# Two mixture-of-experts dispatches: prefix sums by scans, ordering products in bfloat16, weights of the first two tiles loaded inside the dispatch

### What is the reference?

```python
# first mixture: top 1, relu, with biases
probs = softmax(x @ router_W + router_b)
top1 = argmax(probs, axis=-1)
h = relu(einsum('bsd,edf->besf', x, W1) + b1[:, None, :])
y = einsum('besf,efd->besd', h, W2) + b2[:, None, :]
out = einsum('bse,besd->bsd', one_hot(top1, 8) * probs, y)
# second mixture: top 2, gated
m, sel = top_k(x @ gate_w.T, 2)
for e in range(8):
    h = silu(x @ w1[e].T) * (x @ w3[e].T)
    out = out + wte[:, e:e+1] * (h @ w2[e].T)
```

### What was edited?

In both dispatches the prefix sums become two `tensor_tensor_scan` instructions; `fresh` is a vector of zeros and ones that restarts the sum for each expert. The masks `at_slot` and `in_tile` are bfloat16; since a token number up to 2047 isn't exact in bfloat16, it is split in a multiple of 128 and a rest (`token` has two columns), and each ordering product becomes two. Constant casts move to the start of the kernel. In the first dispatch the expert table is written right behind the sums, in the second between the masks of the two choices, where GpSimd multiplies the second choice's tile masks with the numbers. The weight tiles are allocated ahead of `dispatch`, and SyncE loads those of tiles 0 and 1 (with the biases in the first mixture) as soon as the table is written; `expert_tiles` only waits for them and loads from tile 2 on.

```diff
+    def load_first(sp, table, s):
+        e = sp.value_load(table[0:1, s + 2:s + 3], min_val=0, max_val=E - 1)
+        sp.dma_start(w["w1"][:, s, :, :], io[tag + "w1"][bass.ds(e, 1)]...).then_inc(w["first"][s], 16)
+        if gated:
+            sp.dma_start(w["w3"][:, s, :, :], io[tag + "w3"][bass.ds(e, 1)]...).then_inc(w["first"][s], 16)
+        elif s == 0:
+            sp.dma_start(w["b1"][:, :, :], io[tag + "b1"]).then_inc(w["first"][0], 16)
+            sp.dma_start(w["b2"][:, :, :], io[tag + "b2"]).then_inc(w["first"][0], 16)
+        sp.dma_start(w["w2"][:, s, :, :], io[tag + "w2"][bass.ds(e, 1)]...).then_inc(w["first"][s], 16)
...
 def dispatch(...)
+        def find_tiles(dve, c):
+            dve.tensor_tensor(in_tile[:, c, :, :], index..., tile..., ALU.is_equal).then_inc(tiles_known, 1)
+        def number_tiles(engine, c, done):
+            engine.wait_ge(tiles_known, c + 1)
+            engine.tensor_tensor(numbers[:, c, :, :, :],
+                                 in_tile[:, c, :, :].unsqueeze(2).to_broadcast([P, TT, 2, NT]),
+                                 token[:, :, :].unsqueeze(3).to_broadcast([P, TT, 2, NT]), ALU.mult).then_inc(done, 1)
+        @block.sync
+        def _(sp):
+            sp.wait_ge(table_made, 1)
+            load_first(sp, table, 0)
+            load_first(sp, table, 1)
...
-            step(dve.tensor_copy(belowb[:, :], below[:, :]))
-            step(dve.tensor_copy(onesb[:, :], consts["ones"][:, :]))
...
-            while n < TT:
-                step(dve.tensor_tensor(b[:, n:, :], a[:, n:, :], a[:, :TT - n, :], ALU.add))
-                step(dve.tensor_copy(b[:, :n, :], a[:, :n, :]))
-                a, b = b, (pre_a if b is pre_b else pre_b)
-                n *= 2
+            step(dve.tensor_tensor_scan(upto[:, :, :].rearrange("p e t -> p (e t)"), fresh[:, :],
+                                        cnt[:, :, :].rearrange("p e t -> p (e t)"), 0.0, ALU.mult, ALU.add))
...
-            while n < E:
-                step(dve.tensor_tensor(v[:, n:], u[:, n:], u[:, :E - n], ALU.add))
-                step(dve.tensor_copy(v[:, :n], u[:, :n]))
-                u, v = v, (end_a if v is end_b else end_b)
-                n *= 2
+            step(dve.tensor_tensor_scan(end[:, :], consts["ones"][:, 0:E], tiles[:, :], 0.0, ALU.mult, ALU.add))
+            def make_table():
...
+                dve.tensor_scalar(table[:, :], tabf[0:1, :], E - 1.0, None, ALU.min).then_inc(table_made, 1)
+            if K == 1:
+                make_table()
...
+            for c in range(K):
+                find_tiles(dve, c)
+            number_tiles(dve, 0, numbered0)
+            for c in range(K):
                 for t in range(0, TT, 4):
                     dve.tensor_tensor(at_slot[:, c, t:t + 4, :], ...)
+                if c == 0 and K == 2:
+                    make_table()
+            step(dve.tensor_copy(dest[:, :, :], destf[:, :, :]))
...
+        if K == 2:
+            @block.gpsimd
+            def _(pool):
+                number_tiles(pool, 1, numbered1)
...
-                    mm = pe.matmul(porder[:, 0:NT], at_slot[:, c, t, :], in_tile[:, c, t, :],
-                                   start=(c == 0 and t == 0), stop=(c == K - 1 and t == TT - 1))
+                    for n in range(2):
+                        mm = pe.matmul(porder[:, 0:NT], at_slot[:, c, t, :], numbers[:, c, t, n, :], ...)
...
 def expert_tiles(...)
-            every_tile(sp, load)
+            for s in range(2):
+                sp.wait_ge(weights["first"][s], weights["arrivals"][s])
+                sp.sem_inc(w_ready[s], 16 * NW)
+            with sp.Fori(1, NT // 2) as pair:
+                load(pair * 2, 0, pair)
+                load(pair * 2 + 1, 1, pair)
```

More of the change, by code:

```diff
@@ L1282, in shares1, with expert_weights, dispatch @@
     return scalar_work, vector_work
-def dispatch(nc, top, tag, hots, dest, table, NT, order, consts):
+def expert_weights(nc, ctx, tag, io, gated):
+    w = {"w1": ctx.enter_context(nc.sbuf_tensor(tag + "w1", [P, 2, DK, F], F32)),
+         "w2": ctx.enter_context(nc.sbuf_tensor(tag + "w2", [P, 2, FT, D], F32))}
+    if gated:
+        w["w3"] = ctx.enter_context(nc.sbuf_tensor(tag + "w3", [P, 2, DK, F], F32))
+    else:
+        w["b1"] = ctx.enter_context(nc.sbuf_tensor(tag + "b1", [P, E, FT], F32))
+        w["b2"] = ctx.enter_context(nc.sbuf_tensor(tag + "b2", [P, E, D], F32))
+    w["first"] = [nc.alloc_semaphore(name=tag + "first%d" % s) for s in range(2)]
+    w["arrivals"] = [16 * (3 if gated else 4), 16 * (3 if gated else 2)]
+    def load_first(sp, table, s):
+        e = sp.value_load(table[0:1, s + 2:s + 3], min_val=0, max_val=E - 1)
+        sp.dma_start(w["w1"][:, s, :, :], io[tag + "w1"][bass.ds(e, 1)].rearrange("e (k p) f -> p (e k) f", p=P)
+                     ).then_inc(w["first"][s], 16)
+        if gated:
+            sp.dma_start(w["w3"][:, s, :, :], io[tag + "w3"][bass.ds(e, 1)].rearrange("e (k p) f -> p (e k) f", p=P)
+                         ).then_inc(w["first"][s], 16)
+        elif s == 0:
+            sp.dma_start(w["b1"][:, :, :], io[tag + "b1"]).then_inc(w["first"][0], 16)
+            sp.dma_start(w["b2"][:, :, :], io[tag + "b2"]).then_inc(w["first"][0], 16)
+        sp.dma_start(w["w2"][:, s, :, :], io[tag + "w2"][bass.ds(e, 1)].rearrange("e (k p) d -> p (e k) d", p=P)
+                     ).then_inc(w["first"][s], 16)
+    return w, load_first
+def dispatch(nc, top, tag, hots, dest, table, NT, order, consts, load_first):
     with top.stage() as ctx:
@@ L1293, in dispatch @@
         K = len(hots)
-        thr, token, index, below = consts["thr"], consts["token"], consts["index"], consts["below"]
-        belowb, onesb, hotb = sb("belowb", [P, P], BF16), sb("onesb", [P, P], BF16), sb("hotb", [P, TT, E], BF16)
-        hot, cnt, pre_a, pre_b, pos, mine = (sb(n, [P, TT, E]) for n in ("hot", "cnt", "pre_a", "pre_b", "pos", "mine"))
+        thr, token, index, fresh = consts["thr"], consts["token"], consts["index"], consts["fresh"]
+        hotb = sb("hotb", [P, TT, E], BF16)
+        cnt, upto, pos, mine = (sb(n, [P, E, TT]) for n in ("cnt", "upto", "pos", "mine"))
         over = sb("over", [P, E, TT])
-        tiles, end_a, end_b, base = (sb(n, [P, E]) for n in ("tiles", "end_a", "end_b", "base"))
+        tiles, end, base = (sb(n, [P, E]) for n in ("tiles", "end", "base"))
         destf = sb("destf", [P, K, TT])
@@ L1302, in dispatch @@
         slot, tile, place = (sb(n, [P, K, TT]) for n in ("slot", "tile", "place"))
-        at_slot, in_tile = sb("at_slot", [P, K, TT, P]), sb("in_tile", [P, K, TT, NT])
+        at_slot = sb("at_slot", [P, K, TT, P], BF16)
+        in_tile, numbers = sb("in_tile", [P, K, TT, NT], BF16), sb("numbers", [P, K, TT, 2, NT], BF16)
         prank = ctx.enter_context(nc.psum_tensor(tag + "prank", [P, 512], F32))
@@ L1306, in dispatch, with turned @@
         porder = ctx.enter_context(nc.psum_tensor(tag + "porder", [P, 512], F32))
-        chain, counted, tiles_set, slots_set, ordered = (top.semaphore(tag + n) for n in (
-            "chain", "counted", "tiles_set", "slots_set", "ordered"))
+        hot_done, chain, counted, table_made, slots_known, tiles_known, numbered0, numbered1, slots_set, ordered = (
+            top.semaphore(tag + n) for n in (
+                "hot_done", "chain", "counted", "table_made", "slots_known", "tiles_known", "numbered0", "numbered1",
+                "slots_set", "ordered"))
         block = ctx.enter_context(nc.Block())
+        def turned(t):
+            return t.rearrange("p e t -> p t e")
+        def find_tiles(dve, c):
+            dve.tensor_tensor(in_tile[:, c, :, :], index[:, 0:NT].unsqueeze(1).to_broadcast([P, TT, NT]),
+                              tile[:, c, :].unsqueeze(2).to_broadcast([P, TT, NT]), ALU.is_equal).then_inc(tiles_known, 1)
+        def number_tiles(engine, c, done):
[8 more added lines that the diff above has]
+            load_first(sp, table, 1)
         @block.vector
@@ L1313, in _ @@
             step = chained(dve, chain)
-            step(dve.tensor_copy(belowb[:, :], below[:, :]))
-            step(dve.tensor_copy(onesb[:, :], consts["ones"][:, :]))
             if K == 2:
-                step(dve.tensor_tensor(hot[:, :, :], hots[0][:, :, :], hots[1][:, :, :], ALU.add))
+                dve.tensor_tensor(hotb[:, :, :], hots[0][:, :, :], hots[1][:, :, :], ALU.add).then_inc(hot_done, 1)
             else:
-                step(dve.tensor_copy(hot[:, :, :], hots[0][:, :, :]))
@@ L1331, in _ @@
-            step(dve.tensor_tensor(over[:, :, :], a[:, TT - 1, :].unsqueeze(2).to_broadcast([P, E, TT]),
+            step(dve.tensor_copy(turned(cnt[:, :, :]), pcnt[:, 0:TT * E].rearrange("p (t e) -> p t e", e=E)))
+            step(dve.tensor_tensor_scan(upto[:, :, :].rearrange("p e t -> p (e t)"), fresh[:, :],
+                                        cnt[:, :, :].rearrange("p e t -> p (e t)"), 0.0, ALU.mult, ALU.add))
```

(107 more changed lines are left out.)

9 lines of the change are left out of this document (1 added, 8 removed).

### What does the profiler show before the change?

One profiled execution on the slowest core, in us unless ns is written; L12 is line 12 of the kernel. 1 busy time (PEld: TensorE's weight loads), 2 busy tenths in 40 slices (PEclk: granted clock), 3 DMA queues, 4 the chain that ended last, 5 costly groups with the idle time before them and its releaser, 6 DMA issues. The chain is left out here.

```text
span 1792.5 us, 31733 instructions
## 1 busy us (share of the span) xinstructions
PE 1500.7 (84%) x11282; PEld 1309.9 (73%) x11282; DVE 837.9 (47%) x2340; ACT 526.2 (29%) x1298; POOL 414.7 (23%) x603
## 2 busy tenths in 40 slices
PE   2589996659996999999998389999999978985675
PEld 2356664558995788888887389999999976874564
DVE  4466663402222666666665511111111126875996
ACT  1133332112221554444543011111111112334553
POOL 2011010023322433444322000010000025640222
PEclk9699998579998999999999589999999999997888
DMA  4675520188141000000000162342347151100000
GB/s 103 109 107 84 80 37 1 47 280 290 61 129 39 18 2 19 19 19 14 6 8 13 56 233 103 110 164 98 107 151 276 52 153 53 60 13 1 12 12 24
DMA packets 94490, 141.81 MB, mean 79 GB/s; under 512 B 9952, under 2 KB 76896, under 8 KB 94256
## 3 DMA queue, kind: packets, MB, share of 16 engines
q1 hardware_dynamic: 76608, 106.31, 19.7%
q0 software_dynamic: 8848, 26.00, 6.5%
q10 hardware_dynamic: 8928, 8.13, 1.3%
HBM read 113.14 MB, written 14.42 MB: 71 GB/s over the span
## 5 line engine op out<-in xcount | busy, mean ns | idle before, releaser
L1502 PEld LDWEIGHTS f_ph<-f_xgT,f_w 128*128 128x128 f32 x3232 | 374.3, 194 | 29.8 <-issue 25.6
L1502 PE MATMUL f_ph<-f_xgT,f_w 128*128 128x128 f32 x3232 | 376.3, 277 | 23.2 <-DMA f_w<-in_f_w 21.2
L1512 PE MATMUL f_py<-f_w,f_hT 128*128 128x256 f32 x992 | 224.5, 379 | 0.0
L1512 PEld LDWEIGHTS f_py<-f_w,f_hT 128*128 128x128 f32 x992 | 183.5, 190 | 22.7 <-issue 0.2
L1472 POOL DMA_INDIRECT f_xg<-normed_x,order x62 | 59.5, 959 | 581.7 <-PE f_px L1491 480.1
L1576 DVE TENSOR_TENSOR f_hT<-f_ph,f_gate_o 128x512 f32<-128x512 f32 x78 | 53.9, 691 | 267.7 <-ACT f_gate_o L1538 267.7
L936 ACT ACTIVATE a_work<-a_ps,a_bias 128x128 f32<-128x128 f32 (+1 forms) x256 | 104.1, 419 | 171.7 <-issue 86.7
L1136 POOL TENSOR_TENSOR a_work<-a_work,a_recip 128x256 f32<-128x256 f32 (+1 forms) x128 | 103.2, 828 | 147.1 <-DVE a_recip L1055 146.0
L1538 ACT ACTIVATE f_gate_o<-f_ph 128x512 f32<-128x512 f32 x78 | 46.6, 597 | 295.2 <-PE f_ph L1502 295.1
L549 DVE CUSTOM_DVE_ANT_0 a_shut_s<-a_ps,a_neg 128x256 f32<-128x256 f32 x256 | 93.3, 420 | 45.3 <-PE a_ps L328 44.8
L488 ACT ACTIVATE a_pT<-a_ps 128x1024 f32<-128x1024 f32 x64 | 65.5, 1024 | 120.9 <-PE a_ps L328 120.9
(11 more groups left out here) (342 smaller groups left out, 2897.0 us busy)
## 6 DMA issues: line engine op xcount, KB each, us to landing
f_w<-in_f_w SPq DMA_DIRECT2D x70, 1024.0 KB, 7.4
sorted_y<-f_yg ACTq DMA_DIRECT2D x62, 128.0 KB, 1.7
a_qs<-a_part SPq DMA_DIRECT2D x48, 128.0 KB, 4.6
a_ks<-a_part POOLq DMA_DIRECT2D x48, 128.0 KB, 7.4
x<-in_x SPq DMA_DIRECT2D x1, 2048.0 KB, 9.3
a_ctxT<-in_ctxT SPq DMA_DIRECT2D x8, 256.0 KB, 10.7
a_mask<-in_mask SPq DMA_DIRECT2D x8, 256.0 KB, 9.0
a_maskT<-in_maskT SPq DMA_DIRECT2D x8, 256.0 KB, 9.8
```

The source lines that it names most:

```text
L1502: mm = pe.matmul(ph[:, q, n, f * P:(f + 1) * P], w[:, s, k, (q * FQ + f) * P:(q * FQ + f + 1) * P], xgT[:, s, k, :], start=(k == 0), stop= ...
L1512: mm = pe.matmul(py[:, s, 0:D], hT[:, s, f, :], w2[:, s, f, :], start=(f == 0), stop=(f == FT - 1))
```

### How fast was the old version?

| | before |
|---|---|
| median of 3 runs | 1794.24 us (1791.37 to 1795.37) |
| profiled execution: its time, its span | 1794.38 us, 1792.5 us |
| PE busy | 1500.7 us (84%) |
| DVE busy | 837.9 us (47%) |
| ACT busy | 526.2 us (29%) |
| POOL busy | 414.7 us (23%) |
| granted TensorE clock, mean | 0.921 |
| 334 to 380 us: PE busy, clock | 8.30 us, 0.50 |
| 380 to 640 us: PE busy, clock | 234.34 us, 0.95 |
| 990 to 1040 us: PE busy, clock | 19.56 us, 0.50 |
| 1040 to 1460 us: PE busy, clock | 419.55 us, 1.00 |

### What was predicted before the run?

Around both dispatches it saw no engine busy for long, but a serial chain of small VectorE steps, float32 products, then DMA. Gains of 21 + 14.5 - 0.5 = 35 us gave 1759 us, 8 in 10 between 1751 and 1769.

### Did it help?

New time over old: 0.9833, so faster.

| | before | after |
|---|---|---|
| median | 1794.8 us (1791.37 to 1797.5, 4 runs) | 1763.92 us (1761.36 to 1769.43, 4 runs) |
| profiled execution: its time, its span | 1794.38 us, 1792.5 us | 1765.48 us, 1763.6 us |
| PE, DVE, ACT, POOL busy | 1500.7, 837.9, 526.2, 414.7 us | 1487.3, 835.0, 526.8, 416.9 us |

The ratio is 0.9833, with a 95% interval of 0.9803 to 0.9863: 31 us less. TensorE has 13.4 us less to do, about what the ordering products lost (20.8 us busy before, 5.1 after); the other engines' work hardly changed. What went away is waits: of an engine for another, and of TensorE for DMA.

The account below looks back on a forecast made before the run.

Parts of the forecast that it names:

- The orders: Both dispatches: scans, fewer casts and bfloat16 ordering products, with the second's table moved, bring the token orders 7.6 and 10 us earlier.
- The terms named for the second dispatch: Second order: scans 2.6 us, fewer casts 0.8, moved cast 0.2, ordering products 7.3, less 1.3 for doubled token products.
- the moved table: Second dispatch: moving the expert table's writing was counted within the order's 10 us gain, with no size of its own.
- The first mixture's first product: First mixture: loads leave near 344, the gather issued near 352 sets the start, product near 358.5: a gain of 21 us.
- the mis-sized term: Second mixture: table late, SyncE still issuing at the order, weights and gather near 1020, product near 1021: 14.5 us gained.
- Both gains reach the end: Behind the first products the tiles keep PE's pace, so the 21 and 14.5 us reach the kernel's end.
- Set-up: Set-up of the kernel was claimed to cost 0.5 us more.
- The strongest way to the other side: Both mixtures: gathers land behind all megabytes issued ahead, first products as late as before: 1798 us; slower was given 0.01.

### Why was the prediction right, and where a term was off?

The prediction was 1759 us (1751 to 1769), the kernel measured 1763.92 against 1794.8 before: the direction and the range held, and of a forecast gain of 35 us 31 came.

The main cause of the gain is that the wait ahead of each mixture's first expert product was cut at both of its parts, the making of the token order and the landing of the weights. From the first gates to that product it takes 24.9 us in place of 45.2 in the first mixture and 34.6 in place of 45.1 in the second, 20.3 + 10.4 us; every other stretch changed by 4 us or less. With the weight loads moved back behind the dispatch the kernel took 1776.36 us, and the old dispatch with the early loads had a ratio to the kernel before of 0.9904 (17 us): neither half alone is the gain.

Point by point:

- The orders were forecast 7.6 and 10 us earlier, by shorter prefix sums, fewer casts and bfloat16 products that end close behind the last mask. They came 8.0 and 9.3 us earlier. The wait of VectorE for the ordering products fell from 5.37 and 8.25 us to 0.47 and 0.53. With masks and products put back to float32, the orders were 4.5 and 6.3 us later. The terms named for the second dispatch add up to 9.6 us; the other 0.4, for the moved table, has no working.
- The second dispatch fell 0.7 us short of its 10, and a cost came up there that nobody had put in: four masks took 4.58 us in place of 2.49 while GpSimd multiplied the other choice's masks, 2.1 us of it in the first of the four. The GPSIMD Engine Reference of the Trainium skill (Specifications) says that the two engines share their SBUF interfaces, and names VectorE instructions with two SBUF inputs as a case of contention; the 2.1 us agree with that.
- The first mixture's first product was forecast 21 us earlier: 20.3 us, counted from the gates. The weights were there, and the gather set the start, as forecast.
- The second mixture was the mis-sized term: 14.5 us forecast, 10.4 measured. The prediction gave 10 us to the order and 4.5 to the early loads. It had said that SyncE would still be issuing when the order was ready, but took the cost of that too low: it had weights and gather landing 8.4 us behind the order (near 1020, with the order near 1011.6). The weights did (8.3 us), but the gather was used only after 11.2. The table was written 2.2 us later than forecast (18.9 us behind the gates in place of 16.7), behind the slowed masks; SyncE issued until 3.3 us behind the order, the stage could not end before, and the gather left 5.1 us behind the order in place of 1.5, with 3 MB just issued beside it. So the early loads were worth 0.3 us there: with them moved back behind the dispatch, order to product took 12.9 us against 12.6. With the table written first, so that SyncE was done 7.7 us ahead of the order, it took 8.2 us: 5.6 us less than the 13.8 before, where 4.5 had been forecast for a table that comes late. With only tile 0's loads inside the dispatch the gather left 1.9 us behind the order and order to product took 10.7 us: the stage held open and the megabytes beside the gather both count.
- "Both gains reach the end" failed by 4 us in the profiled run: one tile of the first mixture waited 3.62 us for its weights (0.59 before) and then ran its 32 products in 5.46 us in place of 3.73, at a granted clock of 0.69 in place of 1.00. The kernels with early loads lost between 0.4 and 4 us from the first product to the last output of the first mixture, the one with late loads none (173.6 us against 173.8). The kernel with the table written first has the same code in the first mixture, and lost 0.4 us there with a wait of 0.99 us, so part of the 4 us varies from execution to execution. A transfer for the next attention falls among the tiles' loads at that place in all of them; the load that the tile waits for landed 10.8 us after its issue in place of 7.8, and why was not isolated.
- Set-up: 0.5 us forecast. The first statistics start at 13.58 us in place of 13.43, so 0.15.
- The strongest way to the other side was that the gathers land behind all of the megabytes issued ahead, so that nothing is won. The push is real but small: gathers were used 3.2 to 3.9 us after their issue where the loads were nearly through, and 4.9 to 7.5 us beside more of them. On the Trainium skill's page DMA: Bandwidth & Descriptors (Issuing engines are not separate DMA queues) it stands that transfers started by different engines run on the same 16 DMA engines and interleave. By that rule a gather is slowed and not held until all loads end, and the traces agree: in the first mixture the gather landed at 356 us, and the last megabyte issued ahead of it at 362.

### What carries over to other kernels?

A load issued inside a stage gains its full worth only if its issuing ends before the stage would: in the second dispatch six issues took SyncE 5.6 us, and as they ended behind the order, for which the stage waits last, they gave back nearly all that they brought. Write what the loads depend on (here the table of experts) first, even if another result seems more urgent; it moved the order by nothing and the first product by 4.4 us. Two halves of a change that shorten the same wait may not add up: in the first mixture they did (6.3 and 12.8 us alone, 20.3 together), in the second they did not (10.2 and 7.8 alone, 10.4 together). Price the second with the first in place.

### What did the runs show of the hardware?

- VectorE held up by GpSimd: the first group of four 128x512 masks took 2.49 us alone, 3.53 beside a GpSimd multiply of 1.73 us and 4.58 beside one of 3.42 us. The loss is not spread: the first mask took 1.72 and 2.77 us in place of 0.68 and ended 0.55 us behind the multiply in both kernels, as if it had started only when the multiply was through. A multiply handed to GpSimd (1.45 us on VectorE) cost VectorE 2.1 us there. By these two numbers VectorE would be some 0.6 us quicker with the multiply on itself; that is an estimate and was not run.
- Issuing is not always short: of six 1 MB loads issued in a row, SyncE spent 0.39 to 0.42 us on each of the first three, then 1.76, 0.95 and 0.53 us. With the loads moved behind the dispatch one issue in the first mixture took 5.80 us.
- A pause can cost twice: TensorE waited 3.62 us for weights, and its next 32 products took 5.46 us at a granted clock of 0.69 in place of 3.73 at 1.00. In the old dispatch with early loads it was 5.37 us (clock 0.70) after a wait of 2.32; with float32 products a wait of 1.87 us was followed by 3.84 us.
- A scan of 128 elements took 0.43 us where an addition of as many takes 0.29. The page DVE: opcode table, instruction layouts, handler registers and perf-mode slots of the Trainium skill (Datapath and trigger behaviour) says that the scan runs at half throughput; the extra 0.14 us fit that. It still replaced eight steps that spanned 2.0 us.
